# Four-layer graph network on one core: zeroing moved to ScalarE's queue, attention's preparation merged into the node stage, low halves moved from GpSimd to VectorE, layer 3's nodes by groups

## Chip, core and metric

The kernel runs on 1 core of one Trainium2 chip (trn2). The metric is device time in microseconds, the median of the runs. Engines: PE is TensorE, ACT ScalarE, DVE VectorE, POOL GpSimd, SP SyncE. SP, ACT and POOL can issue DMAs. The 16 DMA engines of the core serve all of them.

## The reference, cut to what matters

A graph has 3125 nodes with 256 features (`x`) and 50,000 edges (`src`, `dst`, sorted by `dst`). Four layers follow each other, each with a residual and a layer norm over the 256 features:

```
x = layernorm(x + L0(x))   # angular and radial messages per edge, segment-summed by dst
x = layernorm(x + L1(x))   # 4 x attention: cos(h[src], h[dst]) * beta, softmax over the edges of a dst,
                           #   sum of alpha * h[src], relu
x = layernorm(x + L2(x))   # mean of edge attributes by src, two-matmul MLP with bias and relu
x = layernorm(x + L3(x))   # relu(x[src] + e) segment-summed by dst, MLP, batch norm over the nodes, relu
```

## The kernel before

The nodes are padded to 25 windows (W) of 128. Stages run one after another, each closed by `end_stage()`, which clears semaphores and holds all engines at a barrier.

**setup** (L158 on) loads x into `X`, counts where each window's edges start, and issues the first 12 zero writes. The table `counts` in DRAM has 25 rows of 128 x 3200 floats (1.6 MB, 1.64 million bytes each), one row for each window, and has to be zero before anything is added to it.

**layer0_edges** walks 220 steps of 256 edges. In a step SP loads the edges' records (`rec`, `emb`, ring of 10), POOL gathers 2 x 128 rows of x by indirect DMA (`gather`, L417, up to 6 steps ahead of the compute), ACT makes 8 scaled products and one Silu (9 instructions), PE multiplies them with a one-hot matrix, and DVE adds the sums to `ACC`. In the first 200 steps DVE also compares edge pairs and finds how often each (dst, src) pair occurs (`times`, `cell`). Twelve columns of each 20 steps go to `counts` at once: POOL's `scatter` (L434), for 20 steps at a time. Scatter waits for the comparisons of the 20 steps before (`cells_ready`) and, the first time, for every zero write (`zeroed`). The other columns are kept for later. SP issues the remaining zero writes (13 rows of `counts`, 3 full and one short piece of the table `sums`, and one small one: 18 pieces, together the bytes of 16.2 rows) one per step from step 2 on (L389), between its own edge loads, with 12,800-byte descriptors.

**layer0_nodes** (L747 on) turns each window of `ACC` on PE, mixes it with the weights, and DVE adds it to `X` and norms five windows at a time. POOL meanwhile runs the first 4 rounds of `late_quads` (L284): a round is 8 indirect DMAs (L299) that add 128 kept counts each, four for the front half of the edges, four for the back half. `LATE` is 35 rounds, 280 DMAs.

**prepare_attention** (L1464 on) is a small stage: three DMAs (betas, source ids, a copy `x_kept` of X) and five DVE operations.

**attention** runs four times. For each of 25 windows: SP loads a row of `counts` into `L` (L1004), PE computes 128 x 3200 scores, DVE adds them to L and takes the maximum, ACT takes the exponential (`Ex`) and its high half, DVE the low half (L1360), SP transposes both by DMA, PE mixes with `HS` (high and low half of h). Layer 0 differs: ACT first computes 25 sums of squares (L1155); ACT takes the logarithm of the counts (L1180), DVE masks it (L1294), and SP stores it back to `counts` for the later layers (L1014). Before SP loads a row, it waits until POOL's late quads have reached the number that `need` gives for that window (L999); the windows go in the order 0, 13, 1, 14, ..., so that front and back halves alternate. POOL runs 3 more rounds of `late_quads` (`WITH_NORMS`), waits for them to land, makes the low half of HS (L1256, five subtractions of 128 x 1280), and then runs the other 28 rounds.

**layer2_nodes**, **layer3_edges** are not touched. **layer3_nodes** (L1919 on) runs 7 groups of up to 4 windows through a loop with one buffer: scale (L1978), 8 transposes (L2012), copy `hT` (L2050), matmul (L2019), relu (L2054), matmul (L2027), bias (L2058). Then 14 `bn_stats` (L1985), the batch norm's coefficients, and for each window relu (L2069), transposes (L2036) and residual (L1998). After the last window the layer norm runs: 25 statistics (L731), 25 aggregations, a root, and 25 scalings (L740), with stores to `out` by fives.

## Time and profile before

| | us |
|---|---|
| median of 3 runs | 3988.54 (3983.68 to 3989.94) |
| profiled execution, own time | 3993.32 |
| its span, first to last instruction | 3991.6 |
| busy: PE / DVE / POOL / ACT | 3291.9 / 2851.5 / 2368.8 / 1744.7 |

The busy shares are averages over stages with different limits. What a part of the change is worth has to be read from its own stage: in the stretches by time, in each engine's instructions in order of time, and in what ended its idle time. The stages begin about here: edges of layer 0 at 50.8, its nodes at 900, preparation at 967, attention layer 0 at 973.5, attention layer 1 at 1644, layer 2 at 3116, edges of layer 3 at 3268, its nodes at 3857.

### The profile page before, as it was taken

To read this page: it belongs to the slowest core of one execution; us is meant where nothing else is said; L and a number is where in the kernel's file an instruction comes from. 1 tells how busy PE (TensorE), PEld (TensorE's weight loads), DVE (VectorE), ACT (ScalarE), POOL (GpSimd) and SP (SyncE) were. 2 spreads that over 40 slices of the span, in tenths; PEclk is the share of its full clock that TensorE was granted. 3 is DMA by queue.
4 is the path that set the end of the run, shared out by engine and by line. 5 is a ranking of instruction groups with operands and counts; after the bars stand their busy time and mean duration, and the time that the engine had idled before them with its cause. 6 is when DMAs were issued, how large, how long until landed. Compare 5 with 4: busy or idle time off the path is not lost. (4 is left out here: it accounts for less than half of the span.)

```text
span 3991.6 us, 69676 instructions
## 1 busy us (share of the span) xinstructions
PE 3291.9 (82%) x19240; PEld 2300.4 (58%) x19240; DVE 2851.5 (71%) x6145; ACT 1744.7 (44%) x3207; POOL 2368.8 (59%) x1789
## 2 busy tenths in 40 slices
PE   2899989886677886799996999969999677777764
PEld 1555555555344554577774777747777345555542
DVE  8677777745565775789896889968887456666634
ACT  1777777763454554443343343434333112222223
POOL 2677777777888883155554555545556317777730
PEclk9899999988778888899998999989999789999997
DMA  9633333343798997599996999969999415555550
GB/s 383 215 73 81 73 76 77 77 66 54 170 203 181 217 220 182 152 229 230 235 202 137 233 230 230 204 156 224 232 224 193 102 48 164 158 157 158 158 72 32
DMA packets 1185741, 649.33 MB, mean 163 GB/s; under 512 B 965298, under 2 KB 1143644, under 8 KB 1181980
## 3 DMA queue, kind: packets, MB, share of 16 engines
q1 hardware_dynamic: 1020748, 516.64, 52.7%
q0 software_dynamic: 164816, 130.66, 19.6%
q8 instruction: 70, 1.15, 0.1%
q14 instruction: 107, 0.88, 0.1%
HBM read 371.18 MB, written 112.08 MB: 121 GB/s over the span
## 5 line engine op out<-in xcount | busy, mean ns | idle before, releaser
L1268 POOL DMA_INDIRECT sums<-l_total,l_place x450 | 735.8, 1635 | 651.8 <-issue 373.8
L1101 PE MATMUL ps<-Thi 128*128 128x400 f16 x1600 | 566.0, 354 | 256.6 <-DVE l_L L1309 217.9
L1125 PE MATMUL ps<-Hhi,l_PThi 128*128 128x256 f16 x2500 | 682.2, 273 | 0.9 <-DMA l_PTlo<-l_elo 0.8
L1125 PE MATMUL ps<-Hlo,l_PThi 128*128 128x256 f16 x2500 | 682.2, 273 | 0.0
L1125 PE MATMUL ps<-Hhi,l_PTlo 128*128 128x256 f16 x2500 | 682.1, 273 | 0.0
L535 PE MATMUL ps<-prod,oh 128*128 128x512 f32 x880 | 514.4, 669 | 69.9 <-ACT prod L480 54.4
L299 POOL DMA_INDIRECT counts<-times,cell x280 | 508.0, 1814 | 103.8 <-issue 89.5
L1101 PE MATMUL ps<-Tlo,Thi 128*128 128x400 f16 x1600 | 565.3, 353 | 0.0
L1101 PE MATMUL ps<-Thi,Tlo 128*128 128x400 f16 x1600 | 562.2, 351 | 0.0
L417 POOL DMA_INDIRECT rows<-in_x_blocks,rec x440 | 424.2, 964 | 229.1 <-issue 125.7
L1828 POOL DMA_INDIRECT h_rows<-rows,h_sd x440 | 417.5, 949 | 176.0 <-issue 126.3
L1309 DVE SCALAR_TENSOR_TENSOR l_L<-ps,betas,l_L 128x400 f32<-128x400 f32 x800 | 479.4, 629 | 49.4 <-DMA counts<-l_L 24.5
L1169 ACT ACTIVATE l_E<-l_L,l_neg 128x3200 f32<-128x3200 f32 x100 | 296.5, 2965 | 436.2 <-DVE l_neg L1318 432.7
L1360 DVE TENSOR_TENSOR l_elo<-l_E,l_ehi 128x800 f16<-128x800 f32 x400 | 396.4, 993 | 107.0 <-ACT l_ehi L1175 106.6
L480 ACT ACTIVATE prod<-rows,ra 128x128 f32<-128x128 f32 x1320 | 429.0, 391 | 0.0
L1101 PEld LDWEIGHTS ps<-Thi 128*128 (+1 forms) x1600 | 164.2, 103 | 411.4 <-DVE l_L L1309 228.1
L1856 PE MATMUL ps<-h_msg,h_oh 128*128 128x256 f32 x880 | 250.3, 407 | 127.2 <-ACT h_msg L1869 125.9
L1317 DVE TENSOR_REDUCE l_mx<-l_L 128x1 f32<-128x3200 f32 x100 | 348.6, 3486 | 3.4
L1869 ACT ACTIVATE h_msg<-h_pre 128x512 f32<-128x512 f32 x220 | 138.7, 631 | 447.9 <-DVE h_pre L1909 447.9
L537 PEld LDWEIGHTS ps<-prod,oh 128*128 128x128 f32 x880 | 179.7, 204 | 236.2 <-issue 236.2
L1175 ACT CAST l_ehi<-l_E 128x3200 f16<-128x3200 f32 x100 | 286.0, 2860 | 7.8
L1856 PEld LDWEIGHTS ps<-h_msg,h_oh 128*128 128x128 f32 x880 | 150.2, 190 | 225.4 <-ACT h_msg L1869 200.9
(242 smaller groups left out, 5816.9 us busy)
## 6 DMA issues: line engine op xcount, KB each, us to landing
l_L<-counts SPq DMA_DIRECT2D x100, 1600.0 KB
counts<-zeros SPq DMA_DIRECT2D x25, 1600.0 KB
counts<-l_L SPq DMA_DIRECT2D x25, 1600.0 KB, 6.0
l_ids<-in_ids SPq DMA_DIRECT2D x75, 384.0 KB
h_attr<-in_attr SPq DMA_DIRECT2D x220, 128.0 KB
l_attr<-in_attr SPq DMA_DIRECT2D x75, 192.0 KB
sums<-l_total,l_place POOLq DMA_INDIRECT x450
rows<-in_x_blocks,rec POOLq DMA_INDIRECT x440
```

What stands on the lines that cost most here:

```text
L299: pool.indirect_dma_start(out=self.io["counts"], out_offset=bass.IndirectOffsetOnAxis(ap=self.cell[:, t:t + 1], axis=0), in_=self.times[:, ...
L417: pool.indirect_dma_start(out=rows[:, k, q, :], out_offset=None, in_=io["x_blocks"], in_offset=bass.IndirectOffsetOnAxis(ap=rec[:, k, q, 0 ...
L480: last_op = nc.scalar.activation(prod[:, r, D + (m - 1) * P:D + m * P].rearrange("p (c i) -> p c i", c=2), both, ACT.Copy, scale=ra[:, b % ...
L535: nc.tensor.matmul(out[:, 0:512], oh[:, r, :], prod[:, r, 0:512], start=q == 0, stop=q == 1)
L1101: last = nc.tensor.matmul(ps[:, c % 4, 0:SC], T[a][:, t, q], T[b][:, t, cols], start=(t, a, b) == (0, 0, 0), stop=(t, a) == (1, 1))
L1125: last = nc.tensor.matmul(ps[:, 6 + k, 0:D], PT[a][:, k, t, :], HS[b][:, t, :], start=(t, a, b) == (0, 0, 0), stop=(t, a) == (W - 1, 1))
L1268: pool.indirect_dma_start(out=self.io["sums"], out_offset=bass.IndirectOffsetOnAxis(ap=place[:, k, q:q + 1], axis=0), in_=total[:, k, q, : ...
L1309: nc.vector.scalar_tensor_tensor(L[:, k, cols], ps[:, c % 4, 0:SC], betas[:, layer:layer + 1], L[:, k, cols], ALU.mult, ALU.add).then_inc( ...
L1317: t.link(dve, nc.vector.tensor_reduce(mx[:, k:k + 1], L[:, k, :], AX.X, ALU.max))
L1360: ins = nc.vector.tensor_tensor(parts[1][:, k, cols], Ex[:, cols], parts[0][:, k, cols], ALU.subtract)
L1828: pool.indirect_dma_start(out=rows[:, k, q, :], out_offset=None, in_=io["rows3"], in_offset=bass.IndirectOffsetOnAxis(ap=sd[:, k, q, 0:1], ...
L1856: last = nc.tensor.matmul(ps[:, 2 + b % 2, 0:D], oh[:, (2 * b + q) % 4, :], msg[:, b % 2, q, :], start=q == 0, stop=q == 1)
```

## The change

1. **Zeroing.** The 18 zero writes leave SP's queue. ACT issues one at the head of each of its first 18 steps, in descriptors of 1600 bytes. The 12 of setup stay.
2. **Preparation.** The stage goes away. Its loads follow the weight loads on SP, the iotas stand at the head of POOL's part of the node stage, its five DVE operations come after window 2, the copy `x_kept` after the last norm. The 25 squares move from the head of attention layer 0 to ACT in the node stage, five at a time. `betas`, `squares` and `places` are allocated before the first stage.
3. **Low halves.** In attention layer 0, DVE makes the five subtractions, after the low halves of T; POOL runs its 31 rounds without a break.
4. **Layer 3's nodes.** The scaling goes in place in AGG for all groups ahead; hT and gT have two buffers; PE runs two groups ahead in the transposes and one in the first matmul. `bn_stats` of a group runs as soon as it is there. The relu after the batch norm takes four windows at once, PE has four banks for the way back, statistics and variances follow window by window, and ACT instead of DVE applies the norm, five windows at a time. eps is loaded first; only the first matmul waits for the weights.

```diff
-                        if isinstance(i, int) and s in zeroing:
-                            piece, zero = zeroing[s]
-                            sp.dma_start(piece, zero).then_inc(self.zeroed, 16)
...
+                        if isinstance(s, int) and s < len(pieces):
+                            piece, zero = pieces[s]
+                            act.dma_start(piece, zero, max_dma_last_dim=PIECE).then_inc(self.zeroed, 16)
...
+                sp.dma_start(betas[:], io["betas"].to_broadcast([P, 4])).then_inc(ids_in, 16)
+                sp.dma_start(src_i[:], io["src_s"]).then_inc(ids_in, 16)
+                sp.wait_ge(normed_rows, fives)
+                sp.dma_start(io["x_kept"].rearrange("(w p) d -> p w d", p=P), self.X[:]).then_inc(self.kept, 16)
...
+                def square(g):
+                    act.wait_ge(normed_rows, g + 1)
+                    for w in range(5 * g, 5 * g + 5):
+                        wait_pos(act, squared, w - 1)
+                        nc.scalar.activation(square_out[:, w % 2, :], self.X[:, w, :], ACT.Square,
+                                             accum_out=squares[:, w:w + 1]).then_inc(squared, 1)
...
+                    if w >= 12 and w % 5 == 2:
+                        square(w // 5 - 2)
+                square(fives - 2)
                 root(fives - 1)
+                square(fives - 1)
...
+                def find_places():
+
+                    by_table = lambda t: t[:].rearrange("p (g q) -> p g q", q=TABLES)
+                    every = lambda t: t[:].unsqueeze(1).to_broadcast([P, SUM_TILES // TABLES, TABLES])
+                    dve.wait_ge(ids_in, 32)
+                    dve.wait_ge(lists, 1)
+                    nc.vector.tensor_scalar(betas[:], betas[:], 1.0 / (SN * SN), None, ALU.mult)
+                    nc.vector.tensor_copy(srcf[:], src_i[:]).then_inc(as_float, 1)
+                    dve.wait_ge(as_float, 1)
+                    nc.vector.tensor_scalar(spare[:], srcf[:], float(N), None, ALU.is_ge)
+                    nc.vector.tensor_tensor(by_table(home), by_table(srcf), every(base), ALU.add).then_inc(homes, 1)
+                    dve.wait_ge(homes, 1)
+                    nc.vector.tensor_tensor(by_table(away), every(dump), by_table(home), ALU.subtract)
 
...
+                    if w == 2:
+                        find_places()
...
-                    for_pairs(act, square_first)
-                    square_first(W - 1, 0)
...
-                    self.late_quads(pool, tick, range(WITH_NODES, WITH_NODES + WITH_NORMS))
-                for h in range(HALVES):
+                for h in range(HALVES if layer else 0):
...
-                    self.late_quads(pool, tick, range(WITH_NODES + WITH_NORMS, LATE))
+                    self.late_quads(pool, tick, range(WITH_NODES, LATE))
...
+                for h in range(0 if layer else HALVES):
+                    five = slice(h * W // HALVES, (h + 1) * W // HALVES)
+                    dve.wait_ge(h_high, h + 1)
+                    nc.vector.tensor_tensor(HS[1][:, five, :], H[:, five, :], HS[0][:, five, :],
+                                            ALU.subtract).then_inc(h_low, 1)
...
+                for g, (w, m) in enumerate(GROUPS):
+                    nc.vector.scalar_tensor_tensor(AGG[:, w:w + m, :], self.X[:, w:w + m, :], eps[:],
+                                                   AGG[:, w:w + m, :], ALU.mult, ALU.add).then_inc(h_ready, 1)
                 t = Tally(chain, 0)
-                dve.wait_ge(r2, 2 * (W // 4 + 1))
+                for c, (lo, m) in enumerate(CH):
+                    dve.wait_ge(r2, 2 * c + 2)
+                    for h in range(2):
+                        last = nc.vector.bn_stats(bst[:, h, c, :], Z[:, h, lo:lo + m])
+                last.then_inc(bstats, 1)
+                dve.wait_ge(bstats, 1)
                 for h in range(2):
-                    for c, (lo, m) in enumerate(CH):
-                        nc.vector.bn_stats(bst[:, h, c, :], Z[:, h, lo:lo + m])
-                t.link(dve, nc.vector.engine_nop())
-                for h in range(2):
-                    nc.vector.bn_aggr(bmv[:, h, :], bst[:, h, :, :].rearrange("p c s -> p (c s)"))
-                nc.vector.engine_nop().then_inc(bvar, 1)
+                    last = nc.vector.bn_aggr(bmv[:, h, :], bst[:, h, :, :].rearrange("p c s -> p (c s)"))
+                last.then_inc(bvar, 1)
...
+                def shifts(g):
+                    five = slice(5 * g, 5 * g + 5)
+                    dve.wait_ge(std_ready, g + 1)
+                    nc.vector.reciprocal(std[:, five], std[:, five]).then_inc(inv_ready, 1)
+                    dve.wait_ge(inv_ready, g + 1)
+                    nc.vector.scalar_tensor_tensor(off[:, five], mv[:, five, 0], -1.0, std[:, five], ALU.mult,
+                                                   ALU.mult).then_inc(shifted, 1)
+
+                for w in range(W):
+                    residual(w)
+                    if w:
+                        statistics(w - 1)
+                    if w and w % 5 == 0:
+                        variances(w // 5 - 1)
+                    if w >= 7 and w % 5 == 2:
+                        shifts(w // 5 - 1)
+                statistics(W - 1)
+                variances(fives - 1)
+                shifts(fives - 1)
...
+                turns(0)
+                turns(1)
+                pe.wait_ge(weights_in, 96)
+                first(0)
+                for g in range(len(GROUPS)):
+                    if g + 2 <= last_group:
+                        turns(g + 2)
+                    if g + 1 <= last_group:
+                        first(g + 1)
+                    second(g)
...
+                for g in range(len(GROUPS)):
+                    if g + 2 <= last_group:
+                        move(g + 2)
+                    if g + 1 <= last_group:
+                        relu(g + 1)
+                    bias(g)
...
+                def rectify(g):
+                    w, m = GROUPS[g]
                     for h in range(2):
-                        nc.scalar.activation(zr[:, k, h, :], Z[:, h, bass.ds(w * P, P)], ACT.Relu,
-                                             bias=shf[:, h:h + 1], scale=mul[:, h:h + 1]).then_inc(act_done, 1)
-                for_pairs(act, relu)
-                relu(W - 1, 0)
-                scalar_part(act)
+                        z = Z[:, h, w * P:(w + m) * P]
+                        nc.scalar.activation(z, z, ACT.Relu, bias=shf[:, h:h + 1],
+                                             scale=mul[:, h:h + 1]).then_inc(rectified, 1)
+
+                def root(g):
+                    act.wait_ge(var_ready, g + 1)
+                    nc.scalar.activation(std[:, 5 * g:5 * g + 5], mv[:, 5 * g:5 * g + 5, 1], ACT.Sqrt,
+                                         bias=epsc[:]).then_inc(std_ready, 1)
+
+                def apply(g):
+                    act.wait_ge(shifted, g + 1)
+                    for w in range(5 * g, 5 * g + 5):
+                        last = nc.scalar.activation(self.X[:, w, :], self.X[:, w, :], ACT.Identity,
+                                                    bias=off[:, w:w + 1], scale=std[:, w:w + 1])
+                    last.then_inc(written, 1)
+
+                for g in range(3):
+                    rectify(g)
+                for g in range(fives):
+                    root(g)
+                    if g + 3 <= last_group:
+                        rectify(g + 3)
+                    apply(g)
```

## Rows read from the trace of the kernel before

**Rows 1.** Page, the span in 40 slices: the DMA engines' busy tenths.
```profile
DMA  9633333343798997599996999969999415555550
```
**Rows 2.** Stretches in the edge stage: length, busy us (instructions) by engine, clock, DMA.
```profile
130.00:140.00 10.00, 8.12 (x30) 5.00 (x29) 5.90 (x20) 5.89 (x20) 4.03 (x5) 0.86 1.00 399
180.00:190.00 10.00, 10.00 (x46) 6.40 (x45) 9.27 (x33) 9.27 (x30) 7.87 (x8) 1.00 0.39 76
```
**Rows 3.** POOL in time: start, us, line, operation, idle before it.
```profile
138.38 0.95 POOL L417 DMA_INDIRECT rows<-in_x_blocks,rec  x1 [2.77 <-DMA emb<-in_emb]
...
169.06 1.63 POOL L434 DMA_INDIRECT counts<-soon_times,soon_cell  x1 [0.30 <-issue]
...
886.52 0.97 POOL L417 DMA_INDIRECT rows<-in_x_blocks,rec  x1 [0.30 <-issue]
```
**Rows 4.** ACT's third Silu, and DVE when the first cells are ready.
```profile
76.53 0.28 ACT L463 ACTIVATE hid<-ps 128x128 f32<-128x128 f32 x1 [11.43 <-PE ps L500]
165.72 0.17 DVE L650 TENSOR_TENSOR soon_cell<-a_spot,home 128x12 int32<-128x12 f32 x1
```
**Rows 5.** SP's queue in setup; landing of loads and stores of one row.
```profile
17.99 3.34 SPq L196 DMA_DIRECT2D counts<-zeros  x1
DMA to landing us min/median/max: 5.8/6.0/8.7
```
**Rows 6.** From the node stage to attention layer 0, in time.
```profile
964.64 1.71 DVE L863 TENSOR_SCALAR X<-X,b_mv,b_std 128x256 f32<-128x256 f32 x5
973.52 0.10 POOL L1249 MEMSET l_floor<- 128x1 f32 x1 [6.15 <-POOLq L149]
983.23 0.40 ACT L1155 ACTIVATE l_square_out<-X 128x256 f32<-128x256 f32 x1
```
**Rows 7.** POOL in attention layer 0, DVE's mask, and DVE's low halves by form.
```profile
1009.69 3.73 POOL L299 DMA_INDIRECT counts<-times,cell  x1 [0.30 <-issue]
...
1027.83 13.65 POOL L1256 TENSOR_TENSOR Hlo<-X,Hhi 128x1280 f16<-128x1280 f32 x5 [5.18 <-DMA counts<-times,cell]
1041.62 2.12 POOL L299 DMA_INDIRECT counts<-times,cell  x1
1008.50 3.49 DVE L1294 SCALAR_TENSOR_TENSOR l_L<-l_L 128x3200 f32<-128x3200 f32 x1 [8.94 <-ACT l_L L1180]
L1360 DVE TENSOR_TENSOR l_elo<-l_E,l_ehi 128x800 f16<-128x800 f32 x400 | 396.4, 993 | 107.0 <-ACT l_ehi L1175 106.6
```
**Rows 8.** SP's queue in attention layer 0: its longest wait, and loads of rows.
```profile
SPq L999 <- DMA counts<-times,cell: 24.0, 1, 24.0
1057.75 0.39 SPq L1004 DMA_DIRECT2D l_L<-counts  x1
...
1088.56 0.39 SPq L1004 DMA_DIRECT2D l_L<-counts  x1
...
1516.63 0.39 SPq L1004 DMA_DIRECT2D l_L<-counts  x1
1538.77 0.39 SPq L1004 DMA_DIRECT2D l_L<-counts  x1
```
**Rows 9.** Layer 3's nodes, engine by engine in time.
```profile
3866.87 5.45 PE L2019 MATMUL ps<-hT,V 128*128 128x512 f32 x8 [0.67 <-ACT hT L2050]
3876.64 1.04 PE L2012 MATMUL ps<-ident,i_stage 128*128 128x128 f32 x8
3878.54 3.70 PE L2019 MATMUL ps<-hT,V 128*128 128x512 f32 x8 [0.87 <-ACT hT L2050]
3931.18 7.45 DVE L1985 BATCH_NORM_STATS2 i_bst<-Zi 128x6 f32<-128x512 f32 x14 [13.02 <-ACT Zi L2058]
3940.37 3.42 ACT L2069 ACTIVATE zr<-Zi,i_shf,i_mul 128x128 f32<-128x128 f32 x8 [0.82 <-DVE i_shf L1994]
3964.70 8.26 DVE L731 BATCH_NORM_STATS2 last_st<-Yi  x25 [0.45 <-DVE Yi L1998]
3975.85 8.37 DVE L740 TENSOR_SCALAR X<-Yi,last_mv,last_std  x25 [0.39 <-DVE last_std L737]
```

More of the change, by code:

```diff
@@ L42 @@
 WITH_NODES = 4
-WITH_NORMS = 3
 LOWS = 4
@@ L458, in _ @@
             def _(act):
+                sums = io["sums"].rearrange("(p r) c -> p (r c)", p=P)
+                width = TABLES * TROWS * 65 // P
+                pieces = [(self.count_rows[w], self.zeros[:]) for w in range(ZEROED_FIRST, W)]
+                pieces += [(sums[:, lo:min(lo + NPAD, width)], self.zeros[:, 0:min(NPAD, width - lo)])
+                           for lo in range(0, width, NPAD)]
+                pieces += [(io["counts"][CELLS:CARRIED + NPAD, :].rearrange("(p f) o -> p (f o)", p=P),
+                            self.zeros[:, 0:8 + CARRY])]
+                assert len(pieces) <= UNROLL
                 def silu(i, b):
@@ L886, in attention @@
         n = f"l{layer}_"
-        squared, eps_added, rooted, inverted = (self.sem(n + x) for x in ("sq", "eps", "root", "inv"))
+        eps_added, rooted, inverted = (self.sem(n + x) for x in ("eps", "root", "inv"))
         scaled, turned, t_high, t_low = (self.sem(n + x) for x in ("scaled", "turned", "thigh", "tlow"))
@@ L2014, in body, with first @@
                         last.then_inc(turned, 1)
-                    pe.wait_ge(moved, 2 * i + 2)
+                def first(g):
+                    n = GROUPS[g][1] * P
+                    pe.wait_ge(moved, 2 * g + 2)
+                    wait_pos(pe, r1, 2 * g)
                     for h in range(2):
-                        out = ps[:, 2 + h, 0:n]
                         for t in range(2):
-                            last = nc.tensor.matmul(out, V1[:, t, h * P:(h + 1) * P], hT[:, t, 0:n], start=t == 0,
-                                                    stop=t == 1)
+                            last = nc.tensor.matmul(ps[:, 2 + h, 0:n], V1[:, t, h * P:(h + 1) * P],
+                                                    hT[:, g % 2, t, 0:n], start=t == 0, stop=t == 1)
@@ L2021, in body, with second @@
                         last.then_inc(z1, 1)
-                    pe.wait_ge(r1, 2 * i + 2)
+                def second(g):
+                    n = GROUPS[g][1] * P
+                    pe.wait_ge(r1, 2 * g + 2)
+                    wait_pos(pe, r2, 2 * g)
                     for h in range(2):
-                        wait_pos(pe, r2, 2 * i)
-                        out = ps[:, 4 + h, 0:n]
                         for t in range(2):
-                            last = nc.tensor.matmul(out, V2[:, t, h * P:(h + 1) * P], gT[:, t, 0:n], start=t == 0,
-                                                    stop=t == 1)
+                            last = nc.tensor.matmul(ps[:, 4 + h, 0:n], V2[:, t, h * P:(h + 1) * P],
+                                                    gT[:, g % 2, t, 0:n], start=t == 0, stop=t == 1)
@@ L2035, in turn @@
+                for w in range(W):
+                    pe.wait_ge(rectified, 2 * (w // 4) + 2)
+                    wait_pos(pe, resid, w - 3)
                     for h in range(2):
-                        last = nc.tensor.transpose(ps[:, k, h * P:(h + 1) * P], zr[:, k, h, :], self.ident[:])
+                        last = nc.tensor.transpose(ps[:, w % 4, h * P:(h + 1) * P], Z[:, h, w * P:(w + 1) * P],
+                                                   self.ident[:])
                     last.then_inc(back, 1)
-                for_pairs(pe, turn)
```

225 lines of the change are left out of this document (88 added, 137 removed).

## The prediction, made before the changed kernel ran

> **What bounds the kernel now.** Stages are closed by barriers, so the span is a sum of stages, each with its own limit. I read in this order: the slices of the page, the stretches and POOL's instructions in time for the edge stage, the waits of SP's queue for attention layer 0, and all engines in time for the last stage. The slices show DMA saturated at the very start [rows 1]. The stretches say what follows from it: while the zeros are written, DMA moves 399 GB/s and POOL is busy 4 us of 10; afterwards DMA moves 76 GB/s and PE, DVE and ACT are nearly full [rows 2]. POOL in time shows three phases: while the zeros run, each gather pair waits some 2.8 us for edge records; at 169.06 the first scatter starts; from there to the last gather at 886.52 POOL sits idle only its 0.3 us per instruction. So from 169 on the edge stage is POOL's: 717 us of fixed work. What moves is its start [rows 3].
>
> In attention layer 0 POOL is the limit again, indirectly. SP's longest wait there is 24.0 us for the late counts, ahead of the row loaded at 1516.63; only four windows, about 22.1 us each, come after it [rows 8]. In the last stage nothing overlaps enough: POOL and DMA are idle, PE waits for ACT's copies between its matmuls, and DVE does its statistics alone [rows 9].
>
> **Zeroing.** A piece is 1.64 MB, at 399 GB/s 4.1 us of all DMA engines; a step's gathers add 0.26 MB, 0.65 us. Before, the first piece went out near 62, one per step of about 4.5 us (ACT issues 20 instructions, 9 a step, in 10 us [rows 2]), done soon after 140; then 3.0 us steps (30 instructions in 10 us [rows 2]) led to the first cells at 165.72 [rows 4] and the first scatter at 169.06 [rows 3]. Afterwards, ACT's first piece goes out after two Silus, near 65, but its second only behind step 0, and ACT stands before that step until 76.53 [rows 4], so near 79. 15.2 pieces' worth remain: 62 us. About 21 more gathered steps take 14 us, landing 2. That is 157. A piece of 1600-byte descriptors lands in 6.0 us, with its latency [rows 5]; I allow 6 us over all pieces for the shorter descriptors: zeroed at 163. The cells: 20 steps of 3.0 us plus 0.4 us issue on ACT, and 3 for the tail, from 79: 148 if ACT is never held. SP's queue could be held: a zero write of setup took 3.34 us to issue [rows 5]. If ACT is held so that one piece is under way at a time, steps take 4.1 + 0.65 = 4.75 us and the cells come at 79 + 17 x 4.75 + 3 x 3.4 + 3 = 173, a loss of 4. With two or three under way they come near 164. I take 163: a gain of 6 us. Bounds: if each piece takes its whole 6.0 us in turn, 79 + 15.2 x 6 + 14 = 184, a loss of 15; if zeros never matter, 148, a gain of 21. Whoever queues behind the held ACT is the products, so PE and `added` with them; the records on SP and the gathers run ahead by the ring of 10 and are not late next.
>
> DMA is saturated before the change, so moving the issue elsewhere may give nothing: a rival of its own, below. The Trainium skill, DMA: Bandwidth & Descriptors (Issuing engines are not separate DMA queues), says that DMAs started by different engines run on the same 16 engines and that this saves only issue time; by that rule alone this term is 0 and the sum 52. The trace agrees as far as 399 GB/s during the zeros goes.
>
> **Preparation.** Before: last norm from 964.64 to 966.35, preparation, POOL starts again at 973.52, and ACT squares until 983.6 [rows 6]. After: the DVE work of `find_places` (some 2 us) falls into gaps after window 2, where DVE waits for PE; the first three fives of squares fall into ACT's gaps. The fourth, 5 x 0.40 = 2.0 us [rows 6], stands ahead of the last root and delays the last norm by 1.3; the fifth costs 2.3 more before the barrier. The stage thus closes at 966.35 + 3.6 = 970.0, and POOL starts near 970.8: 2.7 us earlier. The 10 us of squares saved at the head of attention are hidden: window 13's row waits for POOL's counts, not for the squares. If find_places and squares found no gap, the node stage would be 2 + 6 us longer: bound -5; if all were free, +6.5.
>
> **Low halves.** POOL's last tile of the three rounds ends near 1022.65 (1027.83 less 5.18); it waits those 5.18 us for landing and subtracts for 13.65; its next tile starts at 1041.62 [rows 7]. With the 0.3 us of issue that stays, 18.7 us go. Against that: DVE's mask, 3.49 us with both inputs in SBUF, lies over a tile that took 3.73 us [rows 7], where an undisturbed tile takes 1.55. So DVE work of this form holds POOL, at 2.2 us for 3.5 us. The five subtractions on DVE take, from 0.993 us for 800 columns [rows 7], 1.6 us each for 1280, 7.8 in all; by the mask's ratio they cost POOL 4.8 us, by the bare fit of such lows into POOL's gaps 2.6; I take 4. For DVE itself they are hidden: it has nothing to do between the T halves and the second mask, some 15 us. And POOL, being ahead, sees most of one more window, with its mask and low halves: 3 us. Net for late counts: 2.7 + 18.7 - 4 - 3 = 14 us earlier.
>
> Does it arrive? The windows themselves start 0 to 3 us earlier only, and run 22.1 us each when not held. From the row at 1057.75 to the one at 1516.63 are 18 windows, 398 us at that pace against 459 taken, so 61 us were held by POOL [rows 8]. 14 us off leaves the window at 1516.63 still held, so its load, and the end of the layer, come the full 14 us earlier. From 61 us on nothing more would come; we are far from it. Bounds: 8 (hold 7.8 us, a second window of contention), 21 (no hold, no more contention).
>
> The Trainium skill, SBUF — State Buffer (SBUF: two separate sides), says that DVE and GpSimd share a port pair, locked for the whole of an instruction, among others by DVE operations with two SBUF inputs. By that, the subtractions would hold POOL the full 7.8 us, the term would be 10 and the sum 54; the tile over the mask lost 2.2 of 3.5, so the measurement gives less.
>
> **Layer 3's nodes.** Before, the first matmul starts at 3866.87 and needs 5.45 us on the slow clock; a group takes 10.0 us; statistics start at 3931.18 [rows 9]. After: eps is loaded first, the transposes of two groups run at once while the weights land, the first matmul starts near 3865.0 and takes 4.7. Then PE is dense: 8 matmul pieces 3.70, started 3.54 apart, and transposes 1.04, started 0.9 apart [rows 9]. 11 x 3.54 + 4 x 0.9 + 0.2 for the last transposes + 2.2 for the last small group = 45, + 0.8 bias: 3915.4. ACT, 2 copies, 2 relus and 2 biases of under 0.7 each, has 4 us work in 8. Gain 15.8. Of 7.45 us of statistics, 0.5 stay behind the last bias: 7.0. Coefficients stay. Then, from 3940.37 to the end of the scalings at 3984.2 (3975.85 + 8.37) were 43.9 us [rows 9]. After: two relus of 512 columns and a transpose, 2.0 us; DVE per window a residual and a statistic, 0.34 each (25 in 8.26 and 8.37 us [rows 9]), per five 0.9 more: 21.6; then aggregate, root, reciprocal, shift 1.6; five applications on ACT at 0.40 [rows 6]: 2.0. Sum 27.2, gain 16.6; I take 15.5 for waits at semaphores. ACT's own work, 19 us, lies beside. The last store is as before. Term: 15.8 + 7.0 + 15.5 = 38. Bounds: 29 (if DVE's 50 small operations took 0.42 instead of 0.34, 4 us, and PE were late by 0.67, the wait for a copy [rows 9], once in each of 7 groups), 42 (nothing lost at semaphores, PE never late).
>
> **Sum.** 6 + 14 + 38 = 58 us. The profiled execution took 3993.3, 1.7 of them around the span: 3935. The median of the runs lies 4.8 lower, so 3930.5 is expected there; I say 3930. About 0.2%, 8 us, is what a measurement of this kernel tells from no change.
>
> **Rivals.** (a) The edge term fails: ACT is held by its own writes, or the saturated DMA gives nothing. 0 to -15 instead of 6: 3937 to 3952, 0.18. (b) The late counts come earlier but something else holds the windows, or DVE's holds eat the gain: 0 to 4 instead of 14, 3941 to 3944, 0.10. Against it speak the 61 us. (c) Everything goes at its upper bound: 21 + 21 + 42, 3905 at most; cases above 70 together 0.08. (d) Slower: the other terms give 52, so the first scatter would have to come at 169 + 52 + 8 = 229; that means steps of 8 us behind a write, 205 GB/s where 1600-byte stores of one row now land in 6.0 us with latency. Price at 250 GB/s: 6.6 us a step, scatter near 205, still 16 faster. It decides only below 205 GB/s: 0.03. (e) Gaps of layer 3 are not closed, 25 instead of 38: 3943, 0.06. Mine: 0.55. Range 3908 to 3956: from (c)'s edge to (a) with its loss in full.
> Faster by over 0.2% 0.96, within 0.01, slower 0.03.
>
> **What would show it.** First scatter near 163 with the last gather 717 us later; ACT's DMA issues at 0.4 us (3 us and more would be the held case). Node stage closing 3.6 us later than its last norm before, no preparation. No low half on POOL in layer 0, tiles over 2.5 us where DVE subtracts; SP's wait ahead of the row of window 23 near 9 us. Layer 3: PE without gaps for 50 us, statistics done at once, end some 38 us earlier after 3857's counterpart. Wrong would make it: the scatter after 175, or another limit in attention layer 0 before the late counts.

## The result, and the profile after

The changed kernel takes 3925.28 us (median of 4 runs, 3918.2 to 3927.43), before 3988.11: ratio 0.9846, interval 0.9831 to 0.9862. Forecast were 3930 and 3908 to 3956. One of the four executions of the `zeros_spread` version below ran at a granted clock of 0.77 instead of 0.93 and took 4259.5 us; it is left out of that version's median. The profiled execution has a span of 3925.0 us, 66.6 less than before. Since every stage ends at a barrier, the 66.6 can be divided by the first instruction of each stage:

| stage (time in us at which it ends, before and after) | gain in us | forecast |
|---|---|---|
| edges of layer 0, up to the first late count (900.45, 900.86) | -0.4 | +6 |
| nodes of layer 0 and preparation, up to attention (973.52, 970.04) | 3.9 | 14, with the next row |
| attention layer 0 (1644.58, 1623.09) | 18.0 | in the row above |
| attention layers 1 to 3, untouched (3116.11, 3091.52) | 3.1 | 0 |
| layer 2's nodes, layer 3's edges, untouched (3857.11, 3831.80) | 0.7 | 0 |
| layer 3's nodes (3991.6, 3925.0) | 41.3 | 38 |

**Edges.** ACT in time, then POOL (start, us, engine, line, operation, idle before):
```profile
64.95 0.44 ACTq L466 DMA_DIRECT2D counts<-zeros  x1
...
76.84 0.38 ACTq L466 DMA_DIRECT2D counts<-zeros  x1
...
94.08 3.50 ACTq L466 DMA_DIRECT2D counts<-zeros  x1
...
107.26 7.22 ACTq L466 DMA_DIRECT2D counts<-zeros  x1
...
114.57 0.28 ACT L458 ACTIVATE hid<-ps 128x128 f32<-128x128 f32 x1 [4.83 <-issue]
```
```profile
163.82 0.95 POOL L403 DMA_INDIRECT rows<-in_x_blocks,rec  x1 [6.84 <-DMA emb<-in_emb]
...
168.90 1.62 POOL L420 DMA_INDIRECT counts<-soon_times,soon_cell  x1 [0.30 <-issue]
...
887.22 0.97 POOL L403 DMA_INDIRECT rows<-in_x_blocks,rec  x1 [0.30 <-issue]
```
The first issues take 0.4 us; from the seventh on ACT is held 3 to 7 us by each, and "issue" is what its Silus then wait for. The writes are long under way: their median from issue to landing is 18.1 us. The first scatter answers to the one at 169.06 [rows 3] and comes at the same time. The last gather is 718.3 us after it, as before 717.5. Ahead of the scatter the first cells are ready at 164.77 and the last zero write lands at 165.41, but POOL is busy with its own gathers until 168.60: the one at 163.82 had waited 6.84 us for an edge record, and three more follow it.

Stretches, of the zeros and behind them (length, busy us of PE, PEld, DVE, ACT and POOL, clock, DMA share, GB/s); the first answers to [rows 2]:
```profile
130.00:140.00 10.00, 8.23 (x30) 5.09 (x29) 5.88 (x20) 5.64 (x18) 3.79 (x4) 0.84 1.07 380
140.00:150.00 10.00, 7.45 (x26) 4.63 (x25) 5.84 (x19) 5.64 (x18) 3.78 (x4) 0.84 1.07 348
150.00:160.00 10.00, 10.00 (x42) 6.37 (x41) 6.11 (x20) 8.21 (x27) 3.79 (x4) 0.87 1.08 305
```
DMA is as full as before (its share is at or above 1), but moves 380 GB/s instead of 399, and it stays full until nearly 162, where before it was free from 142 on. The last write, issued at 151.4, has landed 14.0 us later.

**Node stage to late counts.** ACT's last square, POOL's start in attention (which answers to [rows 6]), and its tiles under DVE's subtractions and the first mask (to [rows 7]):
```profile
969.06 0.18 ACT L840 ACTIVATION_READ_ACCUMULATOR b_square_out<-X 128x1 f32 x1
```
```profile
970.04 0.10 POOL L1281 MEMSET l_floor<- 128x1 f32 x1 [9.29 <-POOLq L148]
...
987.73 2.66 POOL L298 DMA_INDIRECT counts<-times,cell  x1 [0.30 <-issue]
990.69 2.50 POOL L298 DMA_INDIRECT counts<-times,cell  x1 [0.30 <-issue]
993.49 1.55 POOL L298 DMA_INDIRECT counts<-times,cell  x1 [0.31 <-issue]
995.35 4.54 POOL L298 DMA_INDIRECT counts<-times,cell  x1 [0.30 <-issue]
```
```profile
986.06 7.10 DVE L1465 TENSOR_TENSOR Hlo<-X,Hhi 128x1280 f16<-128x1280 f32 x5
994.97 3.49 DVE L1324 SCALAR_TENSOR_TENSOR l_L<-l_L 128x3200 f32<-128x3200 f32 x1 [1.81 <-ACT l_L L1215]
```
The five subtractions take 7.10 us and lengthen two of POOL's tiles (one indirect DMA of 128 counts each) by 1.1 and 0.95 us; the third long tile lies under the mask. It begins 0.4 us after the mask and ends 1.43 us after the mask's end. SP's queue, its wait for late counts and the rows around it, answers to [rows 8]:
```profile
SPq L1039 <- DMA counts<-times,cell: 123.5, 11, 24.3
```
```profile
1455.61 0.39 SPq L1044 DMA_DIRECT2D l_L<-counts  x1
1496.09 0.39 SPq L1044 DMA_DIRECT2D l_L<-counts  x1
1517.98 0.39 SPq L1044 DMA_DIRECT2D l_L<-counts  x1
```
The held row is loaded 20.5 us earlier than at 1516.63, and is still held.

**Layer 3's nodes**, PE, then DVE and ACT in time, answering to [rows 9]:
```profile
3840.73 4.39 PE L2032 MATMUL ps<-hT,V 128*128 128x512 f32 x8
...
3860.68 1.04 PE L2022 MATMUL ps<-ident,AGG 128*128 128x128 f32 x8
3861.56 3.60 PE L2032 MATMUL ps<-hT,V 128*128 128x512 f32 x8
3864.99 3.60 PE L2042 MATMUL ps<-gT,V 128*128 128x512 f32 x8
3868.43 1.04 PE L2022 MATMUL ps<-ident,AGG 128*128 128x128 f32 x8
```
```profile
3890.40 0.33 DVE L1967 BATCH_NORM_STATS2 i_bst<-Zi 128x6 f32<-128x53 f32 x2 [0.39 <-ACT Zi L2086]
...
3892.26 0.16 DVE L1977 TENSOR_TENSOR i_shf<-i_beta,i_shf 128x2 f32<-128x2 f32 x1
...
3915.82 0.17 DVE L1999 SCALAR_TENSOR_TENSOR i_off<-i_mv,i_std 128x5 f32<-128x5 f32 x1
```
```profile
3892.46 4.34 ACT L2108 ACTIVATE Zi<-Zi,i_shf,i_mul 128x512 f32<-128x512 f32 x6 [0.82 <-DVE i_shf L1977]
...
3916.02 2.56 ACT L2119 ACTIVATE X<-X,i_off,i_std 128x256 f32<-128x256 f32 x5 [0.46 <-DVE i_off L1999]
```
From its second group on PE has no gap over 0.15 us until 3888; a group takes 7.75 us (3860.68 to 3868.43) where it took 10.0. Only the last, short statistics remain behind the last bias. From the coefficients (3892.46) to the end of the scalings (3918.58) it is 26.1 us, before 43.9.

### The profile page after: what moved, and what is told of

Its sections match the earlier page's. It is cut to its first block and busy times, and to the rows that moved or that the text cites. A ratio compares the mean times of both kernels' runs of the same rounds, so it can differ in the third digit from the quotient of the medians.

```text
span 3925.0 us, 69236 instructions
## 1 busy us (share of the span) xinstructions
PE 3280.0 (84%) x19240; PEld 2304.6 (59%) x19240; DVE 2845.7 (73%) x6133; ACT 1743.7 (44%) x3200; POOL 2353.5 (60%) x1784
## 6 DMA issues: line engine op xcount, KB each, us to landing
counts<-zeros ACTq DMA_DIRECT2D x13, 1600.0 KB, 18.1
```

## The experiments

All start from the changed kernel; each was timed beside the kernel before. Four of them (`pool_lows`, `one_input`, `no_mask`, `l3_before`) leave the edge stage alone, and with the changed kernel they give five executions of its zeroing: first scatter at 168.90, 166.62, 166.68, 168.24 and 168.31, last gather at 883.1 to 887.2. So about 2 us there are no difference. The same for attention layers 1 to 3, which nobody touched: 1459 to 1472 us in all fourteen executions. The two untouched stages behind them take 734 to 741. These 13 and 7 us are most of what the totals scatter, so terms are read from the stages.

### Who issues the zeros, and in which descriptors

Back on SP, as before:
```diff
-                            act.dma_start(piece, zero, max_dma_last_dim=PIECE)
+                            sp.dma_start(piece, zero)     # in SP's loop, steps 2 to 19
```


> The changed kernel with its zero writes back on SP in 12,800-byte descriptors, one per step from step 2, as before. Theory (the DMA engines are full while the zeros run, so the end of that stretch does not depend on which engine issues): first scatter within 2 us of 169, total within 5 us of the changed kernel (3925). Rival (holding ACT costs time that holding SP does not, or the other way round): first scatter 5 us or more away from 169, and the total with it.

3920.87 us, ratio 0.984 (0.9824 to 0.9857). First scatter at 165.41, in the kernel before, with the same arrangement, 169.06; their mean is 167.2, that of the five above 167.8. The total is within the theory's 5 us; the scatter came 3.6 us before 169, between the theory's 2 and the rival's 5, and equal arrangements differ by as much. So moving the writes as the change did, to ACT and to 1600-byte descriptors, is worth nothing that one sees. This pair changes the engine and the descriptors together; the next two runs take them apart.

On ACT without the descriptor limit (`max_dma_last_dim` left out):


> The changed kernel, zero writes still on ACT, but in 12,800-byte descriptors. In the changed kernel DMA moved 381 GB/s during the zeros, before 404. Theory (bytes at the DMA engines set ACT's holds of 3 to 7 us): the stretch of held steps shortens by 5%, 3 to 4 us, first scatter at 165 to 166, gathers end 3 us earlier. Rival (the number of pieces in flight or the engine holds ACT, not the rate): holds and first scatter unchanged at 169.

3921.67 us. First scatter at 170.94, so neither: later. ACT's issues take 0.33 to 0.40 us, none is held. But POOL stands, and SP is held in issuing a small edge record:
```profile
88.31 0.95 POOL L403 DMA_INDIRECT rows<-in_x_blocks,rec  x1 [0.30 <-issue]
100.27 0.94 POOL L403 DMA_INDIRECT rows<-in_x_blocks,rec  x1 [11.01 <-DMA emb<-in_emb]
...
109.91 0.94 POOL L403 DMA_INDIRECT rows<-in_x_blocks,rec  x1 [7.44 <-DMA emb<-in_emb]
```
```profile
103.39 7.25 SPq L390 DMA_DIRECT2D emb<-in_emb  x1
```
ACT issues a piece each 3.1 us, which is more than DMA takes; ten are issued by 103, while it falls behind by about four. Edge records from the other queue come late meanwhile, and the steps stop instead of ACT: Silus at 103.00, 109.99, 119.39 and 129.31. I read the hold in the changed kernel as a throttle as well as a cost.

On SP in 1600-byte descriptors:


> The changed kernel with its zero writes on SP in 1600-byte descriptors. Theory: the shorter descriptors cost 5 to 6% of the rate wherever they are issued: 380 GB/s against 404, steps of 4.8 us instead of 4.5, first scatter 4 to 6 us later than 169. Rival (descriptor length costs nothing, the changed kernel's lower rate comes from two engines issuing): 400 GB/s and a first scatter at 169.

3924.96 us. 375 GB/s (100 to 110), steps of 5.3 us, first scatter at 175.24: later by 6 to 10 than with long descriptors on SP. The theory on the descriptors holds, and the cost is at or above the end of its range. On SP these writes took at most 1.35 us to issue, so they did not hold SP as they held ACT.

The four arrangements side by side, first scatter in us: short descriptors on ACT 167.8 (mean of five) and on SP 175.24 (one); long ones on SP 167.2 (mean of two) and on ACT 170.94 (one). With the descriptors kept, the move to ACT gained 7 us for short ones and lost 4 for long ones. The engine and the descriptors do matter, and in the change the two effects cancelled; three of the four corners rest on one or two executions.

### Low halves and what holds POOL

Low halves of layer 0 back on POOL, behind three rounds:
```diff
+                if layer == 0:
+                    self.late_quads(pool, tick, range(WITH_NODES, WITH_NODES + 3))
-                for h in range(HALVES if layer else 0):
+                for h in range(HALVES):
```


> The changed kernel with the five low halves of layer 0 back on POOL, after three rounds and the wait for their landing, as before. Theory (POOL's late counts set layer 0 and every us that POOL spends arrives there): first row held again 16 to 18 us later, layer 0 ends 14 to 18 us later, total near 3941. Rival (the windows were held by something else, the gain came from the preparation): total within 6 us of 3925.

3939.95 us, ratio 0.9885 (0.9868 to 0.9902). Attention layer 0 takes 673.7 us (967.07 to 1640.80) against 653.1: 20.7 for this part alone, somewhat above the range. The 280th late count starts 558.0 us into the layer, in the changed kernel 537.6. What POOL spends arrives in full. Against the kernel before, the last late count starts 17.1 us sooner after the stage's start, not 20.4: this version is itself 3.3 us slower there than the kernel before (558.0 against 554.7). POOL waits 6.83 us for the landing of its three rounds instead of 5.18, and its tiles take 1.1 us more; the rest stays open.

Five products with one input in place of the subtractions:
```diff
-                    nc.vector.tensor_tensor(HS[1][:, five, :], H[:, five, :], HS[0][:, five, :], ALU.subtract)
+                    nc.vector.tensor_scalar(HS[1][:, five, :], HS[0][:, five, :], 0.0, None, ALU.mult)
```


> The changed kernel with DVE's five subtractions (two inputs in SBUF) replaced by five products with zero of the same size (one input in SBUF); the low half of h is left out of layer 0 by it. Theory (DVE operations with two inputs in SBUF hold POOL's indirect DMAs, others do not): the three tiles of 2.66, 2.50 and 4.54 us near 988 to 1000 fall to 1.55 except where a mask lies over them, the late counts come 3 to 5 us earlier, total 3 to 5 us less. Rival (any DVE work of that size on SBUF holds POOL): the tiles stay stretched, no change.

3918.38 us, ratio 0.9835 (0.9818 to 0.9851); as the totals scatter, the stage has to tell. POOL:
```profile
987.95 1.70 POOL L298 DMA_INDIRECT counts<-times,cell  x1 [0.30 <-issue]
989.95 1.56 POOL L298 DMA_INDIRECT counts<-times,cell  x1 [0.30 <-issue]
991.81 1.55 POOL L298 DMA_INDIRECT counts<-times,cell  x1 [0.30 <-issue]
993.67 4.59 POOL L298 DMA_INDIRECT counts<-times,cell  x1 [0.30 <-issue]
```
Both tiles are short now and the one under the mask is not, so the two-input subtractions were what stretched them. But this is worth 1.8 us by the 17th late count (33.9 us into the layer against 35.7) and 1.0 at the last, not 3 to 5: my expectation had counted the mask's tile to them. Products of this kind also run in 0.5 to 0.7 us each instead of 1.5, so the form and the duration were changed together. The rival, that any VectorE work of that length holds POOL, is settled by the trace of the next run.

Layer 0 without the mask:
```diff
-FLOOR = 1.0e-12
+FLOOR = 1.0e-37
-                        nc.vector.scalar_tensor_tensor(L[:, k, :], L[:, k, :], -NO_EDGE, L[:, k, :], ALU.mult, ALU.min)
-                    ... mx[:, k:k + 1], 0.1 * NO_EDGE, ... ALU.is_gt
+                    ... mx[:, k:k + 1], -30.0, ... ALU.is_gt
```


> The changed kernel without the mask of layer 0 (25 DVE operations with two inputs in SBUF, 3.5 us each): the logarithm's floor is 1e-37 instead, so that empty places stand at -85. SP stores the logarithms as soon as ACT has them. Theory (each mask holds POOL 2.2 us or more, 20 of them lie before the last late count): late counts 40 to 50 us earlier, which is more than the 41 us that the windows are still held, so layer 0 runs at the windows' own pace of 21 to 22 us from there: layer 0 ends 35 to 45 us earlier, total 3880 to 3890. Rival (the mask is hidden and POOL is stretched by the low halves and other work instead): stretched tiles remain, gain under 15 us.

3848.41 us, ratio 0.9652 (0.9636 to 0.9668). POOL's group, first of the changed kernel, then without the mask (busy us, mean ns):
```profile
L298 POOL DMA_INDIRECT counts<-times,cell x280 | 508.6, 1816 | 93.0 <-issue 91.1 <-DMA counts<-times,cell 1.8
```
```profile
L298 POOL DMA_INDIRECT counts<-times,cell x280 | 453.5, 1620 | 94.0 <-issue 91.8 <-DMA counts<-times,cell 2.1
...
968.89 0.10 POOL L1281 MEMSET l_floor<- 128x1 f32 x1 [10.53 <-POOLq L148]
...
1556.36 0.10 POOL L1281 MEMSET l_floor<- 128x1 f32 x1 [87.75 <-POOLq L148]
```
The same 280 DMAs take 55.1 us less: some 22 masks fell into their time, so 2.5 us for each mask of 3.49. What is left without the mask tells the two theories apart. VectorE's row maximum reads the same 128 x 3200 floats in the same 3.49 us, but has one input in SBUF:
```profile
1094.90 3.49 DVE L1340 TENSOR_REDUCE l_mx<-l_L 128x1 f32<-128x3200 f32 x1
```
```profile
1094.42 1.55 POOL L298 DMA_INDIRECT counts<-times,cell  x1 [0.30 <-issue]
1096.28 1.55 POOL L298 DMA_INDIRECT counts<-times,cell  x1 [0.30 <-issue]
1098.13 1.55 POOL L298 DMA_INDIRECT counts<-times,cell  x1 [0.30 <-issue]
```
All 59 tiles that meet such a maximum take 1.55 to 1.57 us. Of the attention layer's 248 tiles 31 are still long (over 1.7 us, 18.5 us in all over 1.55 each): 29 under the low halves of the exponentials (up to 2.35 us), 2 under the subtractions of h, all of them operations with two inputs in SBUF. The 177 tiles that meet neither take 1.55 to 1.63, among them 15 that meet only additions of scores, which have one input in SBUF and one in PSUM. So it is the two inputs in SBUF, not the length, that hold POOL; the rival had this small part, that some long tiles remain. In the changed kernel the tiles in time show how: 22 of them began under a mask, and each ended 1.42 to 1.44 us after the mask's end; 22 were under way when a mask began, and took 1.55 to 1.57 as if it were not there.

The late counts end 51.5 us earlier in the layer. The layer itself is 65.6 us shorter, well beyond my 35 to 45: I had capped the gain at the time for which windows were held, at 22 us a window. Without 3.5 us of DVE each, the windows ran at 17.5 us where not held, so they are still held (SP waits 119.2 us in all) and POOL's gain arrives whole, with 14 us of faster last windows on top (from the last late count to the layer's end 101.4 us instead of 115.5). The total fell by 76.9; what is beyond the 65.6 lies in stages that this version does not touch.

### Layer 3's nodes alone

The function of the kernel before in the changed kernel:


> The changed kernel with layer 3's nodes as before. Theory: they are worth 41 us by the two traces (93.2 us against 134.5), so the total comes to 3966. Rival (part of the 41 us is what the stage before it gives or takes, edges of layer 3): total under 3960 with the stage's start moved.

3962.6 us, ratio 0.995 (0.9933 to 0.9966). From the start of the last edge product (3817.90) to the end it is 137.2 us; the changed kernel has 96.6, before had 138.1. So the term is 40.6 to 41.5, and stays in its stage. Against the medians of the changed kernel, of the one with zeros back on SP and of the one with products (3925.28, 3920.87, 3918.38) it is 37, 42 and 44.

### Placing the zeros better

Zeros early (6 on ACT ahead of step 0, 12 on SP at steps 8 to 26, long descriptors):


> The changed kernel, zero writes spread by where engines stand idle: ACT issues 4 before its first Silu (it waits from 52 to 63 there) and 2 after its second, SP issues the other 12 at its steps 8 to 26, 12,800-byte descriptors. Theory (the DMA engines idle from 60 to 80, where they moved 12 to 235 GB/s, and each held step costs 2 us): zeros landed near 142, cells near 145, first scatter at 143 to 150 instead of 169, and as the rest of the stage is POOL's 717 us the gathers end 19 to 25 us earlier, total near 3903. Rival 1 (POOL's 717 us hold only with gathers run ahead; a later limit takes over): gathers end less than 10 us earlier. Rival 2 (edge records land behind the early zeros and delay the first products beyond 76): scatter at 160 or later.

3904.69 us, ratio 0.9805 (0.9784 to 0.9827). The total is what the theory said, but by luck. Its stage did what both rivals said, to within 0.2 us: the first Silu came at 78.47 instead of 63.27, the first scatter at 159.84, and the last gather at 876.64 is 8.3 us before the mean of the five, not 19 to 25. Rival 1's reason did not show, since POOL took 716.8 us from the scatter on, as always. From 97 on the steps ran at 3.1 us through all zeros; the cells came at 151.2. The other 12 us of the total lie in later stages, which this version does not touch.

All on ACT by a schedule (2 ahead, 3 after the second Silu, 13 over steps 0 to 18):


> The changed kernel, all 18 zero writes on ACT in 12,800-byte descriptors, by a schedule: 2 before its first Silu, 3 after its second, 13 over steps 0 to 18 (one each 1.5 steps, about what the DMA engines can take beside the gathers). Theory: there are two causes of a late first scatter, the backlog of writes at the DMA engines behind which records and gathers stand, and the held engine; with neither, the first Silu comes by 70, steps run at 3.1 us from 76 on, cells near 142 and the first scatter near 145 to 152, against 168 of the changed kernel; gathers end 16 to 23 us earlier, total near 3902. Rival (POOL's gathers and the ring of records are the limit by now): cells near 145 but first scatter at 158 or later, as in the version with early zeros (159.84).

3929.22 us. It failed: first Silu at 70.78, and POOL waits 8.85 and 7.92 us for records at 94.93 and 105.05, then again at 150.69; first scatter at 170.75. The two pieces ahead had drained by 66 (DMA moved 47 GB/s from 66 to 72); they came on top of setup's writes and only delayed the first records. Four more went out from 72.46 to 74.52. I read that as a backlog that a pace near the full rate doesn't work off; no run changes the number of pieces alone.

> The same schedule of zeros and no mask in layer 0 (logarithm's floor 1e-37). The two lie in different stages closed by a barrier, so their gains add: 3848 less what the paced zeros give, 3825 to 3832. Rival (late counts start earlier against the windows, gains overlap): 3840 or more.

3861.07 us, ratio 0.9671 (0.9658 to 0.9684). First scatter at 166.91; as the schedule gives nothing, neither does the pair. The expectation fell with its first half. Its profiled execution is 7.2 us longer than that of the version without the mask, and attention layers 1 to 3, which neither touches, took 1470.7 us against 1463.2.

All on SP, the first five at steps 2 to 6, the rest thinned out:
```diff
+                zeroing = dict(zip([2, 3, 4, 5, 6, 8, 10, 12, 13, 15, 16, 18, 20, 21, 22, 23, 24, 25], pieces))
```


> The changed kernel, all 18 zero writes on SP in 12,800-byte descriptors, at SP's steps 2 to 6, 8, 10, 12, 13, 15, 16, 18 and 20 to 25: the first five fill the DMA engines while they would idle before 76, without delaying the first Silu at 63, the others come at about 0.6 a step. Theory (a backlog of zero writes delays records and gathers; at a pace that DMA can take, steps run at 3.1 us): cells near 142 to 146, first scatter near 145 to 155, gathers end 13 to 22 us earlier than the changed kernel's 885, total near 3905. Rival (POOL's 54 gathers ahead of the first scatter, each behind its records, are late whatever the zeros do): cells near 145, scatter at 158 or later, gain under 10 us.

3911.26 us (median of three), ratio 0.9824 (0.9797 to 0.985). Cells, from DVE, and POOL's gathers up to the scatter:
```profile
141.94 0.17 DVE L659 TENSOR_TENSOR soon_cell<-a_spot,home 128x12 int32<-128x12 f32 x1
```
```profile
147.01 0.94 POOL L417 DMA_INDIRECT rows<-in_x_blocks,rec  x1 [2.56 <-DMA emb<-in_emb]
...
157.02 1.62 POOL L434 DMA_INDIRECT counts<-soon_times,soon_cell  x1 [0.30 <-issue]
```
The cells come 22.6 us earlier than in the changed kernel (164.56), the scatter only 11.9: in POOL's order the gathers of step 26 stand ahead of it, and they were late by their records, which SP issues between its last zeros. Last gather at 873.48, 11.5 before the mean of the five. Theory and rival are both half right: cells at 142 as both said, the scatter and the gain just short of the theory's ranges and just outside the rival's.

The same, without the mask:


> The same placing of the zeros, and no mask in layer 0. Theory: the gains lie in stages closed by a barrier and add up: the time without the mask (3848) less what the spread zeros give, 3828 to 3836; beats the changed kernel by 2.3%. Rival: the earlier start of the late counts is lost in layer 0, 3845 or more.

3837.73 us (3837.57 to 3839.8), ratio 0.964 (0.9623 to 0.9658), 10.7 below the version without the mask, and 2 us above the range of 3828 to 3836. The last gather comes at 873.45 instead of 884.93, and attention layer 0 takes 587.2 us instead of 587.5, so the gains of the two stages add. This is the fastest of all, 87.6 us (2.2%) below the changed kernel.

All fourteen executions have 54 gathers ahead of the first scatter, one each 1.25 us when nothing is late. In twelve of them the scatter starts 0.3 us after the last of these gathers, so neither cells nor zeros held it; in `pool_lows` and `l3_before` the cells came last, by 0.8 and 0.1 us. What differs is when the first gather runs and how long POOL waits for records after it: 42.6 us in the kernel before, 40.8 in the changed one, 29.7 with the zeros spread, and 15.1 with the early zeros, whose first gather comes 15 us later.

Left untried is the edge stage with no zeros at all: the table would be read unwritten.

## Why the prediction was right, and where it was not

**The whole.** 58 us were forecast, 62.8 measured by the medians and 66.6 in the two profiled executions. By terms it was 6, 14 and 38 against -0.4, 21.9 and 41.3 of these 66.6, and 3.8 of drift in stages that nobody touched. One term was wrong and two too small. The errors went against each other, so that the total lies within 5 us of the forecast is in part luck; that it lies in the range is not, since the two large terms came at the upper ends of their own bounds.

**Zeroing: wrong, rival (a) happened.** I took ACT's first writes, held steps of 4.75 us and a gain from the earlier start. ACT was held, with steps of 4.9 us, and the dates that I worked out came nearly as forecast: the cells at 164.6 (forecast 164, then 163), the zeros landed at 165.4 (forecast 163). What failed is the last step. I set 163, a time for cells and zeros, against 169.06, the time of the scatter, and called the difference a gain of 6. Against the cells before, 165.72, it was 2.7 at most. Between cells and scatter stand POOL's gathers: with the zeros back on SP the cells came at 157.23 and the scatter at 165.41. The other sizes in the working were off as well. Before, the steps had taken 4.8 us too (ten of them between the Silus at 89.91 and 138.15), not 4.5, so the held steps were hardly longer than those they replaced. And SP's early writes had filled DMA from 60 on (253 GB/s in 60 to 70, 419 in 70 to 80, where ACT's reached 165 and 217). With the later start and the lower rate DMA stayed full until nearly 162 instead of 142, and POOL's last long wait for a record ended at 163.8 instead of 144.0. The bound of 148 adds up to 150 by its own numbers. What held is that from the first scatter the stage is POOL's 717 us: 716.5 to 719.1 in fourteen executions, so every us gained at the scatter arrives.

Rival (a) had priced the total at 3937 to 3952. Its mechanism came, its time did not, because the other two terms were 11 us larger than I had them.

The rule of the Trainium skill, DMA: Bandwidth & Descriptors (Issuing engines are not separate DMA queues), gave 0 for this term, and the trace agrees with the sum: -0.4 here, 167.2 against 167.8 on average over the experiments. With the descriptors kept it does not, by the few executions there are: 7 us gained and 4 lost. What the runs show beside the rule is that the issuing engine's queue decides who stands, ACT in its writes or POOL for its records.

**Preparation: right, 0.8 us small.** Close of the stage at 970.0 was forecast, 969.1 to 970.0 came. POOL started in attention at 970.04, forecast 970.8: 3.5 us earlier than at 973.52 instead of 2.7. `find_places` lay in 918.6 to 920.8, DVE's next residual right behind it.

**Low halves: mechanism right, the two charges against it mis-sized.** I took 18.7 less 4 for the subtractions less 3 for a further window. Measured at the 280th late count, from the start of the layer, it is 17.1 us. By POOL's own time this is 18.5 for the subtractions and the wait that are gone (5.18 + 13.65 less 0.3), 0.2 less in its 248 tiles (457.8 us against 458.0) and 1.6 more between them (82.0 against 80.4). So the two charges together came to nothing in the tiles: 60 were long against 59, 73.4 us over 1.55 each against 73.6. The subtractions' own 2.1 us (forecast 4) are in these 73.4, and taking them away gave 1.0 at the last count. The charge for a further window was wrong in kind: POOL's stretch of work is bounded by its own 280 DMAs, and held windows follow it, so as many masks fell into it as before, 22. The version with the low halves back on POOL puts the term at 20.4 instead of 17.1; the forecast was below both. With the 3.5 of the start the last count comes 20.6 us earlier, and the held row shows 20.5; 14 had been the forecast, 21 the bound.

The Trainium skill, SBUF — State Buffer (SBUF: two separate sides), has whichever of the two starts first keep the port pair for its whole instruction, and the other block. From that I had made a hold of the full 7.8 us, and called the measured 2.2 of 3.5 less than the rule. The traces agree with the rule tile by tile: a tile that begins under a mask ends 1.42 to 1.44 us after the mask's end, in 22 of 22, and the same holds for the two tiles that began under a subtraction. The other half, a tile under way that blocks VectorE, does not show: all 25 masks take 3.49 us, though tiles were under way when 22 of them began. The operations are cheaper on average, 2.5 us for a mask and 2.1 for all five subtractions, because a tile already under way goes on undisturbed, and because a tile waits for the end of the one subtraction that it began under and not for the next.

**Layer 3's nodes: right, 3 us small.** The last bias ends at 3890.4, 58.6 us after the stage's start instead of 74.1: 15.5, forecast 15.8. The period is 7.75 us, not 7.98 (2 x 3.54 + 0.9), because the products start 3.43 us apart, and the first starts 1 us later than I had it. With the statistics, the coefficients are 22.6 us earlier, forecast 22.8. The norm phase gave 17.7 (43.85 to 26.12) where I took 15.5: the 1.1 us that I allowed for semaphores were not spent, and DVE's row of residuals and statistics took 19.7 us (3894.76 to 3914.43) where I had 21.6. The last stores gave 1.0 more. None of the gaps of rival (e) is there.

The other rivals: (b) fell with the 20.5 us that arrived; (c) had its bounds in the late counts and in layer 3, but not in the edges; (d) would have needed 205 GB/s, and it was 380.

## What to carry to other kernels

A bulk write that nobody waits for soon is best placed by its rate: fill the DMA engines where they idle, then issue no faster than they drain. Of the placements tried here, the two that thinned most of the writes out on SP had the last gather 8 and 11 us earlier, and one of a like pace on ACT gained nothing. A faster issue moved the stall to the small loads (`act_long`). Ahead of a time-critical instruction look at its own engine's program order, too: the scatter was held by gathers, not by what it was computed from. And where an engine is the bound of a stage, look for the operations of others that stretch its instructions: here leaving out one VectorE operation per window shortened one layer by 65.6 us, 51.5 of them by way of GpSimd, where the whole change gave 62.8.

## What the runs showed of the hardware

- While the zero writes filled DMA, it moved 370 to 383 GB/s in all with descriptors of 1600 bytes and 399 to 424 with those of 12,800 (stretches of 10 us, gathers and records included), on either queue.
- Writes of 1600-byte descriptors held ACT 3 to 7 us each from the seventh on; on SP the same writes took at most 1.35 us to issue. In descriptors of 12,800 bytes ACT issued the same bytes in 0.34 us each, with a like number of writes under way, but then SP was held 4.2 to 7.3 us in issuing three small edge records. Whether it is the number of descriptors that fills a queue was not measured by itself.
- GpSimd's indirect DMA takes 1.55 us. One that began under a mask (a VectorE operation with two inputs in SBUF) ended 1.42 to 1.44 us after it, in all 242 cases of the eleven executions that start at least 0.09 us into the mask, and took 3.1 to 4.8 us in all. Under a subtraction it took 2.5 and 2.7, under a low half up to 2.4. One already under way was not touched, and did not lengthen the mask. Row maxima of the same 3.49 us, with one input in SBUF, left it at 1.55 to 1.57. The other way round, GpSimd's subtractions of h in the kernel before (two inputs in SBUF) lie over two of VectorE's low halves, which took 2.54 and 2.86 us instead of 0.98.
